# Second attention: value products in one block per two pairs, three PSUM banks for scores, one for finished groups

## The chip, the cores and the metric

The kernel runs on one core of one Trainium2 chip. The core has five engines with a queue of instructions each: TensorE (PE, matrix products into PSUM), VectorE (DVE), ScalarE (ACT), GpSimd (POOL) and SyncE (SP, which issues transfers). They run side by side and wait for one another through semaphores. The metric is the device time of one execution in microseconds (us), taken as the median of several runs. Beside them one execution was recorded by the profiler; all times inside the kernel are from that execution, counted from the start of its span.

## What is computed

The whole program is a small language model block: token levels, a first attention with relative positions, a second attention, and a layer of routed experts. Only the second attention is touched by the change:

```python
h = rmsnorm(X, norm1_w)
q = (h @ wq).reshape(B, S, N_HEADS, D_HEAD)
k = (h @ wk).reshape(B, S, N_HEADS, D_HEAD)
v = (h @ wv).reshape(B, S, N_HEADS, D_HEAD)
scores = jnp.einsum('bshd,bthd->bhst', q, k) * scale
attn = jax.nn.softmax(scores, axis=-1)
ctx = jnp.einsum('bhst,bthd->bshd', attn, v).reshape(B, S, d)
X = X + ctx @ wo
```

In this run B is 8, S is 256, D is 256, with 16 heads of 16 numbers each, so there are 128 pieces of work of one head in one batch row.

## The kernel before

`full_attention` computes scores, softmax numerator and products with the values. Its 128 heads are counted by the loops as follows. A *pair* is two heads that follow one another (64 pairs); a *group* is two pairs, four heads (32 groups); a *unit* is eight heads, four pairs (16 units), and is what the loads of Q and K come in. Q and K lie in memory as bf16 parts; twelve transfers of SyncE (`load_packed`) fetch a unit into `QK`. Loads of units 0 to 3 are issued before or at the start of the stage, and from unit 4 on SyncE waits for the place in the ring of three (`RB`) to be free and issues twelve more.

For each head TensorE makes the scores once with queries on the partitions (`scores`, line 1045, two products into bank 0 or 1 of PSUM), only so that VectorE can find each query's maximum (`reduce_max`, line 1176, into `m`). Four heads' maxima are turned by VectorE (`turn`, line 1168), moved by GpSimd in four small copies (`move`, line 1109, into one of two buffers `MR`), and written by a transfer that ScalarE issues (`max_row`, line 1130) into an extra row of the queries in `QK`. TensorE then makes the scores a second time, with keys on the partitions and the maximum already taken off through the extra row (`less_max`, line 1060, four products per pair, into banks 2 and 3 or 4 and 5). ScalarE takes the exponential of a whole pair (line 1146, into `PT`). Last, TensorE multiplies with the values (`weigh`, line 1075): a group has eight such products in the program, each is two instructions in the trace, and four of them run beside one another in 32 columns each. A finished group lies in bank 6 or 7, by its number, and is copied out (`keep_out`) by ScalarE for even groups (line 1137) and by VectorE for odd ones (line 1160).

The order is written out by hand. TensorE computes the first scores for eight pairs ahead (`LEAD`); then, for each pair x, it makes the first scores of one head of pair x + 8, `less_max` of pair x, the first scores of the other head of pair x + 8, and one half of the value products of the group before (the half with the first or the second 128 keys, by whether x is even). The eight pairs at the end have no scores to make any more. Each piece waits for what it reads and for the bank that it writes: scores of head x wait for the maximum of head x - 2, `less_max` of pair x for the exponential of pair x - 2, the value products of a group for the copy of the group two before. At the end of its queue SyncE issues eight transfers of 512 KB each with weights for the experts (`WG`, line 1030), without a wait. The stages are blocks with a barrier between them: `route` starts when every engine has come to the end of `full_attention`.

Of the kernel before, what the change touches and what calls it, by code (L numbers as in the profile page):

```python
# [10 lines left out]
ACT = mybir.ActivationFunctionType  # L11
AX = mybir.AxisListType

B, S, D = 8, 256, 256
T = B * S
H, DK = 16, 16
L = 32
E, F = 8, 512
P = 128
# [13 lines left out]
KP = SLOTS * DK  # L33
# [3 lines left out]
HG = 4  # L37
# [7 lines left out]
PADV = 32  # L45


RB = 3
# [16 lines left out]
def names(n):  # L65
    return [str(i) for i in range(n)]
# [919 lines left out]
def full_attention(nc, g, a):  # L986
# [4 lines left out]
    sem, ps = g.sem, g.ps  # L991
    (s_sc, s_max, s_mt, s_mv, s_lg, s_exp, s_pv, s_vs, s_pad) = (
        sem("fa_" + n) for n in "scores max turned moved less exp pv values pad".split())
    s_row, s_ot = ([sem("fa_" + n + k) for k in names(2)] for n in ("row", "out"))
    s_ld, QK = g.s_ld, g.QK
    HP = H // 2
    PAIRS = B * HP
# [1 line left out]
    UNITS = 2 * B  # L999
    GROUPS = B * NG  # L1000
    LEAD = HP
    BLK = 32
    BLKS = P // BLK
    LOADED = 2 * SLOTS * 16
    with ExitStack() as c:
# [6 lines left out]

        def out_of(y):
            b, grp = divmod(y, NG)
            return g.OT[:, 2 * b:2 * b + 2, grp], ps[:, 6 + y % 2, 0:S].rearrange("p (f i) -> p f i", f=2)

        with nc.Block() as block:
            @block.sync
# [13 lines left out]
            @block.tensor  # L1032
            def _(pe):
                mm = nc.tensor.matmul

                def scores(x):

                    b, h = divmod(x, H)
                    if h % UNIT == 0:
                        u = x // UNIT  # L1040
                        pe.wait_ge(s_ld[u % LOADS], (u // LOADS + 1) * LOADED)
                    if x >= 2:
                        pe.wait_ge(s_max, x - 1)
                    for half in range(2):
                        last = mm(ps[:, h % 2, half * S:(half + 1) * S], QK[0:KP, b % RB, 0, h, half * P:(half + 1) * P], QK[0:KP, b % RB, 1, h],  # L1045
                                  start=True, stop=True)
                    last.then_inc(s_sc, 1)

                def less_max(x):

                    b, hp = divmod(x, HP)
                    if x % 2 == 0:
                        q = x // 2
                        pe.wait_ge(s_row[q % 2], (q // 2 + 1) * 16)
                    if x >= 2:
                        pe.wait_ge(s_exp, x - 1)
                    for k in range(2):
                        h = 2 * hp + k
                        for jh in range(2):
                            last = mm(ps[:, 2 + 2 * (x % 2) + k, jh * S:(jh + 1) * S], QK[:, b % RB, 1, h, jh * P:(jh + 1) * P], QK[:, b % RB, 0, h],  # L1060
                                      start=True, stop=True)
                    last.then_inc(s_lg, 1)

                def weigh(y, jhs):

                    b, grp = divmod(y, NG)
                    if jhs[0] == 0:
                        if grp == 0:
                            pe.wait_ge(s_vs, b + 1)
                        pe.wait_ge(s_exp, 2 * y + 2)  # L1070
                        if y >= 2:
                            pe.wait_ge(s_ot[y % 2], y // 2)
                    for jh in jhs:
                        for k in range(HG):
                            last = mm(ps[32 * k:32 * k + PADV, 6 + y % 2, 0:S],
                                      Vs[:, b % 2, jh, HG * grp + k], PT[:, y % 2, k, jh], start=jh == 0, stop=jh == 1, skip_group_check=True)
                    if jhs[-1] == 1:
                        last.then_inc(s_pv, 1)

                for x in range(2 * LEAD):  # L1080
                    scores(x)
                    if x >= 2:
                        spin(nc, g, 4, 1)
                for x in range(PAIRS):
                    ahead = 2 * (x + LEAD)
                    if ahead < B * H:
                        scores(ahead)
                    less_max(x)
                    if ahead < B * H:
                        scores(ahead + 1)  # L1090
                    if x >= 2:
                        weigh(x // 2 - 1, (x % 2,))
                weigh(GROUPS - 1, (0, 1))

            @block.gpsimd
            def _(pool):
# [27 lines left out]
            @block.scalar  # L1124
            def _(act):
                def max_row(q):

                    b, grp = divmod(q, NG)
                    act.wait_ge(s_mv, (q + 1) * BLKS)
                    act.dma_start(QK[KP:KR, b % RB, 0, grp * HG:(grp + 1) * HG].rearrange("p h (f i) -> p (h f) i", f=2), MR[:, q % 2]  # L1130
                                  ).then_inc(s_row[q % 2], 16)

                def keep_out(y):

                    act.wait_ge(s_pv, y + 1)
                    to, src = out_of(y)
                    nc.scalar.activation(to, src, ACT.Copy).then_inc(s_ot[0], 1)

                for q in range(3):
                    max_row(q)  # L1140
                for x in range(PAIRS):
                    act.wait_ge(s_lg, x + 1)
                    y = x // 2
                    if x % 2 == 0 and y >= 2:
                        act.wait_ge(s_pv, y - 1)
                    nc.scalar.activation(PT[:, y % 2, 2 * (x % 2):2 * (x % 2) + 2], ps[:, 2 + 2 * (x % 2):4 + 2 * (x % 2)].rearrange("p k (j i) -> p k j i", j=2),  # L1146
                                         ACT.Exp, scale=QK_SCALE).then_inc(s_exp, 1)
                    if x % 2 and (x + 5) // 2 < GROUPS:
                        max_row((x + 5) // 2)
                    if x % 4 == 0 and x:  # L1150
                        keep_out((x - 4) // 2)
                keep_out(GROUPS - 2)

            @block.vector
            def _(dve):
                def keep_out(y):

                    dve.wait_ge(s_pv, y + 1)
                    to, src = out_of(y)
                    nc.vector.tensor_copy(to, src).then_inc(s_ot[1], 1)  # L1160

                def turn(q):

                    b, grp = divmod(q, NG)
# [7 lines left out]
                for x in range(B * H):  # L1172
                    b, h = divmod(x, H)
                    dve.wait_ge(s_sc, x + 1)
                    grp, k = divmod(h, HG)
                    nc.vector.reduce_max(m[:, b % 2, grp, 2 * k:2 * k + 2], ps[:, h % 2].rearrange("p (f j) -> p f j", f=2), AX.X).then_inc(s_max, 1)  # L1176
                    if x % HG == 1 and x > HG:
                        turn(x // HG - 1)
                    y = x // HG - 6
                    if x % 8 == 4 and y > 0:  # L1180
                        keep_out(y)
                turn(GROUPS - 1)
                for y in range(B * H // HG - 5, GROUPS, 2):
                    keep_out(y)


def route(nc, g, a):
# [671 lines left out]
```

## Time and profile before

| | |
|---|---|
| Median of 3 runs | 771.84 us (768.56 to 773.08) |
| Profiled execution | 769.5 us |
| Its span in the trace | 767.7 us |
| PE busy | 735.8 us (96%) |
| DVE busy | 452.9 us (59%) |
| ACT busy | 354.3 us (46%) |
| POOL busy | 192.1 us (25%) |
| Reductions of line 1176 | 128, 683 ns each |
| Exponentials of line 1146 | 64, 1024 ns each |
| Products of lines 1045, 1060, 1075 | 256, 256 and 512 |

The span is the time from the first to the last recorded instruction; the 1.8 us around it are not in the trace. Busy shares are means over a whole program of stages with different limits, so they don't tell what holds the second attention, which runs from about 302 to 412 us. A matmul's recorded duration is the time through the engine's pipeline; what a piece costs is read from one start to the next.

### The profile page before, as it was taken

What the parts mean: (1) busy time and instruction counts of PE and PEld (TensorE: products, weight loads), DVE (VectorE), ACT (ScalarE), POOL (GpSimd) and SP (SyncE); (2) the same over time, 40 slices, a digit from 0 to 9 for tenths busy, and PEclk for the clock granted to TensorE, in tenths of its full rate; (3) what the DMA queues carried; (4) which work ended last, traced back from release to release, by engine and by line L of the source; (5) the groups of instructions that cost most, each with busy time, mean ns of one, the idle gap of its engine ahead of it and who ended that gap; (6) DMA issues with size and microseconds to landing.
All of it is one profiled execution on the core that took longest, in us unless ns stands there. A gap on an engine that the chain in (4) does not pass through costs nothing. (4 is left out here: it accounts for less than half of the span.)

```text
span 767.7 us, 19039 instructions
## 1 busy us (share of the span) xinstructions
PE 735.8 (96%) x7243; PEld 568.0 (74%) x7244; DVE 452.9 (59%) x1098; ACT 354.3 (46%) x596; POOL 192.1 (25%) x294
## 2 busy tenths in 40 slices
PE   5899999999999998999998999999999999999998
PEld 2677777777668876455544874558999999999997
DVE  7777676776636555999972866512444444444442
ACT  2677777777624453577664213101433333333331
POOL 5500000000003332333320540465123222222222
PEclk9999999999999999999999989999999999999999
DMA  4500000000012445444464901124332323232322
GB/s 164 211 3 2 3 3 3 2 3 3 3 49 59 115 138 165 124 129 119 123 248 156 367 21 30 64 78 138 90 49 46 50 42 54 41 55 41 55 36 48
DMA packets 71393, 59.99 MB, mean 78 GB/s; under 512 B 7632, under 2 KB 62752, under 8 KB 71328
## 3 DMA queue, kind: packets, MB, share of 16 engines
q1 hardware_dynamic: 62896, 48.63, 20.4%
q0 software_dynamic: 7152, 9.38, 7.3%
q10 hardware_dynamic: 1280, 1.08, 0.4%
q8 instruction: 46, 0.75, 0.4%
q14 instruction: 19, 0.16, 0.1%
HBM read 35.78 MB, written 23.22 MB: 77 GB/s over the span
## 5 line engine op out<-in xcount | busy, mean ns | idle before, releaser
L1462 POOL DMA_INDIRECT out<-ex_Y,ex_to x39 | 60.6, 1553 | 167.6 <-DVE ex_Y L1776 164.6
L611 ACT ACTIVATE la_PT<-ps 128x512 f32<-128x512 f32 x128 | 69.5, 594 | 46.5 <-PE ps L512 46.1
L1176 DVE TENSOR_REDUCE fa_m<-ps 128x2 bf16<-128x512 f32 x128 | 84.2, 683 | 6.7 <-PE ps L1045 5.5
L1722 DVE TENSOR_TENSOR ex_hT<-ps,ex_sl 128x512 f32<-128x512 f32 x39 | 27.0, 692 | 99.5 <-PE ps L1547 99.5
L1146 ACT ACTIVATE fa_PT<-ps 128x1024 f32<-128x1024 f32 x64 | 65.4, 1024 | 39.9 <-PE ps L1060 39.7
L1547 PEld LDWEIGHTS ps<-ex_xT,V 128*128 128x128 f32 x640 | 74.5, 192 | 1.5 <-ACT ex_xT L1605 0.5
L1547 PE MATMUL ps<-ex_xT,V 128*128 128x128 f32 x640 | 74.8, 275 | 0.3 <-ACT ex_xT L1605 0.3
L1554 PE MATMUL ps<-WD,ex_hT 128*128 x312 | 73.8, 379 | 0.0
L1547 PEld LDWEIGHTS ps<-ex_xT,XS 128*128 128x128 f32 x608 | 70.8, 192 | 0.9
L1547 PE MATMUL ps<-ex_xT,XS 128*128 128x128 f32 x608 | 71.0, 275 | 0.0
L630 DVE TENSOR_TENSOR la_SM<-ps,la_SA 128x512 bf16<-128x512 f32 x64 | 44.2, 691 | 36.2 <-PE ps L498 18.6
L1554 PEld LDWEIGHTS ps<-WD,ex_hT 128*128 128x128 f32 x312 | 56.3, 190 | 6.1
L625 DVE CAST V<-ps 96x512 bf16<-96x512 f32 x64 | 43.4, 684 | 13.6 <-PE ps L477 13.0
L1609 ACT ACTIVATE ex_sl<-ps 128x512 f32<-128x512 f32 x39 | 23.3, 597 | 60.9 <-PE ps L1547 60.9
L1045 PE MATMUL ps<-QK 96*128 96x256 bf16 x256 | 49.6, 275 | 1.9 <-DVE fa_m L1176 1.3
L498 PE MATMUL ps<-V,ErT 96*128 96x64 bf16 x1024 | 51.1, 192 | 0.0
L495 PE MATMUL ps<-XS,OH 96*128 96x128 bf16 x512 | 49.9, 219 | 0.6 <-ACT la_PT L611 0.5
L764 POOL MEMSET pj_half<- 128x2 f32 x1 | 0.1, 105 | 181.9 <-POOLq L439 181.9
L647 DVE TENSOR_REDUCE la_m<-ps 128x4 bf16<-128x512 bf16 x64 | 43.4, 678 | 2.9 <-PE ps L505 2.8
L1045 PEld LDWEIGHTS ps<-QK 96*128 96x128 bf16 x256 | 19.2, 98 | 31.6 <-DVE fa_m L1176 22.9
L1109 POOL COPY fa_MR<-fa_MT 8x32 bf16<-8x32 bf16 x128 | 25.6, 200 | 67.7 <-issue 48.7
L498 PEld LDWEIGHTS ps<-V,ErT 96*128 96x128 bf16 x1024 | 42.4, 97 | 0.0
(260 smaller groups left out, 1407.2 us busy)
## 6 DMA issues: line engine op xcount, KB each, us to landing
QK<-qk_parts SPq DMA_DIRECT2D x192, 64.0 KB, 2.3
qk_parts<-pj_parts SPq DMA_DIRECT2D x16, 384.0 KB, 2.8
expert_in<-zfill SPq DMA_DIRECT2D x1, 5070.0 KB, 16.9
ex_XR<-expert_in SPq DMA_DIRECT2D x39, 130.0 KB, 2.1
WG<-in_e_gate SPq DMA_DIRECT2D x8, 512.0 KB, 6.8
WU<-in_e_up SPq DMA_DIRECT2D x8, 512.0 KB, 10.4
WD<-in_e_down SPq DMA_DIRECT2D x8, 512.0 KB, 10.0
out<-HS SPq DMA_DIRECT2D x3, 512.0 KB, 4.1
```

The lines of the kernel that those rows point to most:

```text
L495: mm(bank[:, :, b], g.OH3[:, w0:w0 + P], AQ[:, ch % 2, :, b, at], start=b == 0, stop=False, skip_group_check=True)
L498: last = mm(bank[:, :, :, i], g.ErT[:, w0:w0 + P], QB[:, ch % 2, :, :, k * QI + i], start=False, stop=False, skip_group_check=True)
L611: nc.scalar.activation(PT[:, n // 2 % 2, jh, n % 2], ps[:, 2 * (n % 2) + jh], ACT.Exp, scale=QK_SCALE).then_inc(s_exp[jh], 1)
L625: nc.vector.tensor_copy(QB[:, ch % 2, grp], ps[0:KP, bank].rearrange("p (h b i) -> p b i h", b=BP, h=HG)).then_inc(s_qb, 1)
L630: nc.vector.tensor_tensor(SM[:, n % 2], ps[:, 2 * (n % 2) + 1], SA[:, n % 2], ALU.max).then_inc(s_mx, 1)
L647: nc.vector.reduce_max(m[:, n % 2], XT.rearrange("p (q j) -> p q j", q=4), AX.X).then_inc(s_m, 1)
L1045: last = mm(ps[:, h % 2, half * S:(half + 1) * S], QK[0:KP, b % RB, 0, h, half * P:(half + 1) * P], QK[0:KP, b % RB, 1, h], start=True, st ...
L1146: nc.scalar.activation(PT[:, y % 2, 2 * (x % 2):2 * (x % 2) + 2], ps[:, 2 + 2 * (x % 2):4 + 2 * (x % 2)].rearrange("p k (j i) -> p k j i", ...
L1176: nc.vector.reduce_max(m[:, b % 2, grp, 2 * k:2 * k + 2], ps[:, h % 2].rearrange("p (f j) -> p f j", f=2), AX.X).then_inc(s_max, 1)
L1462: nc.gpsimd.indirect_dma_start(out=outs, out_offset=bass.IndirectOffsetOnAxis(ap=to[:, n:n + 1], axis=0), in_=Y[:, n], in_offset=None, com ...
L1547: last = mm(ps[:, 2 * k + n, f * P:(f + 1) * P], own[n][:, k, cc, f * P:(f + 1) * P], xT[:, n, cc], start=cc == 0, stop=cc == 1)
L1554: last = mm(ps[:, 5, 0:D], hT[:, n, f], flatD[:, bass.ds(e + f * D, D)], start=f == 0, stop=f == FC - 1)
```

## The change

Three edits go together. The value products of a group are made in one block of eight (sixteen in the trace) behind the second of two pairs, in place of a half behind each pair. The scores get three banks, 0, 1 and 7, used in turn, so that a head waits for the maximum three heads before. Finished groups have bank 6 alone, and ScalarE copies out all of them, right behind the value products and behind its issue of the maxima; VectorE copies none, and the value products of a group wait for the copy of the group before.

```diff
+    BANKS = (0, 1, 7)
...
         def out_of(y):
             b, grp = divmod(y, NG)
-            return g.OT[:, 2 * b:2 * b + 2, grp], ps[:, 6 + y % 2, 0:S].rearrange("p (f i) -> p f i", f=2)
+            return g.OT[:, 2 * b:2 * b + 2, grp], ps[:, 6, 0:S].rearrange("p (f i) -> p f i", f=2)
...
-                    if x >= 2:
-                        pe.wait_ge(s_max, x - 1)
+                    if x >= 3:
+                        pe.wait_ge(s_max, x - 2)
                     for half in range(2):
-                        last = mm(ps[:, h % 2, half * S:(half + 1) * S], QK[0:KP, b % RB, 0, h, half * P:(half + 1) * P], QK[0:KP, b % RB, 1, h],
+                        last = mm(ps[:, BANKS[x % 3], half * S:(half + 1) * S], QK[0:KP, b % RB, 0, h, half * P:(half + 1) * P], QK[0:KP, b % RB, 1, h],
...
-                def weigh(y, jhs):
+                def weigh(y):
...
-                    if jhs[0] == 0:
-                        if grp == 0:
-                            pe.wait_ge(s_vs, b + 1)
-                        pe.wait_ge(s_exp, 2 * y + 2)
-                        if y >= 2:
-                            pe.wait_ge(s_ot[y % 2], y // 2)
-                    for jh in jhs:
+                    if grp == 0:
+                        pe.wait_ge(s_vs, b + 1)
+                    pe.wait_ge(s_exp, 2 * y + 2)
+                    if y:
+                        pe.wait_ge(s_ot, y)
+                    for jh in range(2):
...
-                    if x >= 2:
-                        weigh(x // 2 - 1, (x % 2,))
-                weigh(GROUPS - 1, (0, 1))
+                    if x % 2 and x >= 3:
+                        weigh(x // 2 - 1)
+                weigh(GROUPS - 1)
...
-                    if x % 4 == 0 and x:
-                        keep_out((x - 4) // 2)
-                keep_out(GROUPS - 2)
+                    if x % 2 and x >= 3:
+                        keep_out((x - 3) // 2)
+                keep_out(GROUPS - 1)
...
-                    y = x // HG - 6
-                    if x % 8 == 4 and y > 0:
-                        keep_out(y)
                 turn(GROUPS - 1)
-                for y in range(B * H // HG - 5, GROUPS, 2):
-                    keep_out(y)
```

On TensorE, in the steady part of the loop, this stood before for two pairs (line 1045 is a head's first scores, 1060 is `less_max` of a pair, 1075 half a group's value products):

```order
L1045 MATMUL ps<-QK 128x256 x2
L1060 MATMUL ps<-QK 128x256 x4
L1045 MATMUL ps<-QK 128x256 x2
L1075 MATMUL ps<-fa_PT,fa_Vs 32x256 x4
L1045 MATMUL ps<-QK 128x256 x2
L1060 MATMUL ps<-QK 128x256 x4
L1045 MATMUL ps<-QK 128x256 x2
L1075 MATMUL ps<-fa_PT,fa_Vs 32x256 x4
```

In the changed kernel the same place reads as follows (lines 1046 and 1061 are the first scores and `less_max` there):

```order
L1046 MATMUL ps<-QK 128x256 x2
L1061 MATMUL ps<-QK 128x256 x4
L1046 MATMUL ps<-QK 128x256 x4
L1061 MATMUL ps<-QK 128x256 x4
L1046 MATMUL ps<-QK 128x256 x2
L1075 MATMUL ps<-fa_PT,fa_Vs 32x256 x8
```

The first half of the value products has moved behind the second pair, and the last scores of one pair are followed at once by the first scores of the next.

On ScalarE four pairs of the steady loop read like this before, with the semaphores that each row waits for (line 1146 is the exponential of a pair, 1137 the copy of a finished group, 1130 the issue of a group's maxima; `fa_pv` counts finished groups, `fa_less` pairs of scores, `fa_moved` GpSimd's moves):

```order
L1146 ACTIVATE fa_PT<-ps 128x1024 [waits fa_pv,fa_less]
L1137 ACTIVATE OT<-ps 128x2x128 [waits fa_pv]
L1146 ACTIVATE fa_PT<-ps 128x1024 [waits fa_less]
L1130 DMA QK<-fa_MR 1x8x128 [waits fa_moved]
L1146 ACTIVATE fa_PT<-ps 128x1024 [waits fa_pv,fa_less]
L1146 ACTIVATE fa_PT<-ps 128x1024 [waits fa_less]
L1130 DMA QK<-fa_MR 1x8x128 [waits fa_moved]
```

In the changed kernel two pairs read as follows, up to the next exponential (the lines are 1145, 1129 and 1136 there):

```order
L1145 ACTIVATE fa_PT<-ps 128x1024 [waits fa_pv,fa_less]
L1145 ACTIVATE fa_PT<-ps 128x1024 [waits fa_less]
L1129 DMA QK<-fa_MR 1x8x128 [waits fa_moved]
L1136 ACTIVATE OT<-ps 128x2x128 [waits fa_pv]
L1145 ACTIVATE fa_PT<-ps 128x1024 [waits fa_pv,fa_less]
```

The copy comes once for every two pairs where it came once for every four, and it now stands directly behind the issue of the maxima and ahead of the next pair's exponential.

## Rows read from the trace of the kernel before

**Rows 1.** The page, chain that ended last, share of the span by engine and line

```profile
PE 38%; DMA 1%; issue 0%; DVE 0%; ACT 0%; DVEq 0%; POOLq 0%
PE ps L1547 18%; PE ps L1554 9%; PE ps L1485 6%; PE ps L1512 3%; PE ps L1538 1%; DMA out<-ex_Y,ex_to 1%; DMA HS<-out 0%; PE ps L185 0%; DVE ex_Y L1776 0%; DVE HS L1811 0%; ACT ex_xT L1605 0%; DVEq L1413 0%; POOLq L1413 0%; POOLq L1467 0%; PE ps L1521 0%
```

**Rows 2.** Busy time in stretches: us, engines (x instructions), PEclk, DMA share, GB/s

```profile
317.85:392.41 74.56, 74.56 (x773) 41.06 (x769) 68.73 (x133) 52.34 (x61) 22.71 (x102) 1.00 0.45 130
405.00:415.00 10.00, 7.38 (x82) 3.73 (x79) 1.96 (x5) 5.09 (x7) 0.10 (x1) 1.00 0.16 46
450.00:455.00 5.00, 3.66 (x21) 3.13 (x22) 3.87 (x14) 1.11 (x3) 3.15 (x4) 0.96 0.02 3
455.00:460.00 5.00, 5.00 (x19) 3.36 (x20) 1.95 (x8) 0.30 (x1) 1.82 (x3) 0.50 0.00 0
460.00:465.00 5.00, 4.70 (x19) 2.71 (x18) 1.91 (x15) 1.58 (x2) 0.00 (x0) 0.86 0.11 31
```

**Rows 3.** Timeline of PE, two pairs: start us, us, instruction, count

```profile
344.25 0.39 PE L1045 MATMUL ps<-QK 96*128 96x256 bf16 x2
344.48 0.60 PE L1060 MATMUL ps<-QK 97*128 97x256 bf16 x4
344.92 0.38 PE L1045 MATMUL ps<-QK 96*128 96x256 bf16 x2
345.24 0.64 PE L1075 MATMUL ps<-fa_PT,fa_Vs 128*32 128x256 f32 x8
345.81 0.39 PE L1045 MATMUL ps<-QK 96*128 96x256 bf16 x2
...
347.36 0.39 PE L1045 MATMUL ps<-QK 96*128 96x256 bf16 x2
```

**Rows 4.** Timeline of VectorE while scores were made ahead

```profile
308.95 2.44 DVE L1176 TENSOR_REDUCE fa_m<-ps 128x2 bf16<-128x512 f32 x4
311.31 0.20 DVE L1168 STREAM_TRANSPOSE fa_MT<-fa_m 128x32 bf16<-128x32 bf16 x1
```

**Rows 5.** Timeline of SyncE, the whole run of loads, and its last twelve

```profile
304.84 83.02 SPq L983 DMA_DIRECT2D QK<-qk_parts  x152
...
380.28 7.58 SPq L983 DMA_DIRECT2D QK<-qk_parts  x12
```

**Rows 6.** Waits of SyncE, 303 to 395: total us, times, longest

```profile
SPq L983 <- DMA qk_parts<-pj_parts: 2.7, 1, 2.7
```

**Rows 7.** Line 983, 303 to 395: duration of an issue in ns, and landing

```profile
L983 SPq DMA_DIRECT2D QK<-qk_parts x152: 303/431/1717, 304.8 to 387.1; - x152
...
DMA to landing us min/median/max: 2.1/2.3/3.7
```

**Rows 8.** Timeline of PE: first scores of pair 60, last value block

```profile
392.41 0.39 PE L1045 MATMUL ps<-QK 96*128 96x256 bf16 x2
...
410.20 1.07 PE L1075 MATMUL ps<-fa_PT,fa_Vs 128*32 128x256 f32 x16 [0.54 <-ACT fa_PT L1146]
```

**Rows 9.** Timeline of ScalarE: two first exponentials, then the end

```profile
313.32 1.96 ACT L1146 ACTIVATE fa_PT<-ps 128x1024 f32<-128x1024 f32 x2 [12.21 <-PE ps L1060]
...
395.65 0.63 ACTq L1130 DMA_DIRECT2D QK<-fa_MR  x1
...
401.91 0.38 ACT L1137 ACTIVATE OT<-ps 128x256 f32<-128x256 f32 x1
402.18 1.03 ACT L1146 ACTIVATE fa_PT<-ps 128x1024 f32<-128x1024 f32 x1
402.40 0.63 ACTq L1130 DMA_DIRECT2D QK<-fa_MR  x1
403.13 1.02 ACT L1146 ACTIVATE fa_PT<-ps 128x1024 f32<-128x1024 f32 x1
```

**Rows 10.** Timeline of GpSimd, the last group's moves

```profile
401.38 0.99 POOL L1109 COPY fa_MR<-fa_MT 8x32 bf16<-8x32 bf16 x4 [1.15 <-DMA QK<-fa_MR]
```

**Rows 11.** Timeline of VectorE, its last copy of a finished group

```profile
411.34 0.42 DVE L1160 COPY OT<-ps 128x256 f32<-128x256 f32 x1 [3.49 <-PE ps L1075]
```

More of the change, by code:

```diff
@@ L993, in full_attention @@
         sem("fa_" + n) for n in "scores max turned moved less exp pv values pad".split())
-    s_row, s_ot = ([sem("fa_" + n + k) for k in names(2)] for n in ("row", "out"))
+    s_row, s_ot = [sem("fa_row" + k) for k in names(2)], sem("fa_out")
     s_ld, QK = g.s_ld, g.QK
@@ L1062, in less_max @@
                     last.then_inc(s_lg, 1)
-                def weigh(y, jhs):
+                def weigh(y):
                     b, grp = divmod(y, NG)
-                    if jhs[0] == 0:
-                        if grp == 0:
-                            pe.wait_ge(s_vs, b + 1)
-                        pe.wait_ge(s_exp, 2 * y + 2)
-                        if y >= 2:
-                            pe.wait_ge(s_ot[y % 2], y // 2)
-                    for jh in jhs:
+                    if grp == 0:
[4 more added lines that the diff above has]
+                    for jh in range(2):
                         for k in range(HG):
-                            last = mm(ps[32 * k:32 * k + PADV, 6 + y % 2, 0:S],
+                            last = mm(ps[32 * k:32 * k + PADV, 6, 0:S],
                                       Vs[:, b % 2, jh, HG * grp + k], PT[:, y % 2, k, jh], start=jh == 0, stop=jh == 1, skip_group_check=True)
-                    if jhs[-1] == 1:
-                        last.then_inc(s_pv, 1)
+                    last.then_inc(s_pv, 1)
                 for x in range(2 * LEAD):
@@ L1136, in keep_out @@
                     to, src = out_of(y)
-                    nc.scalar.activation(to, src, ACT.Copy).then_inc(s_ot[0], 1)
+                    nc.scalar.activation(to, src, ACT.Copy).then_inc(s_ot, 1)
                 for q in range(3):
@@ L1149, in _ @@
                         max_row((x + 5) // 2)
-                    if x % 4 == 0 and x:
-                        keep_out((x - 4) // 2)
-                keep_out(GROUPS - 2)
+                    if x % 2 and x >= 3:
+                        keep_out((x - 3) // 2)
+                keep_out(GROUPS - 1)
             @block.vector
             def _(dve):
[L1156 to L1160, printed above, removed]
                 def turn(q):
@@ L1175, in _ @@
                     grp, k = divmod(h, HG)
-                    nc.vector.reduce_max(m[:, b % 2, grp, 2 * k:2 * k + 2], ps[:, h % 2].rearrange("p (f j) -> p f j", f=2), AX.X).then_inc(s_max, 1)
+                    nc.vector.reduce_max(m[:, b % 2, grp, 2 * k:2 * k + 2], ps[:, BANKS[x % 3]].rearrange("p (f j) -> p f j", f=2), AX.X).then_inc(s_max, 1)
                     if x % HG == 1 and x > HG:
                         turn(x // HG - 1)
-                    y = x // HG - 6
-                    if x % 8 == 4 and y > 0:
-                        keep_out(y)
                 turn(GROUPS - 1)
-                for y in range(B * H // HG - 5, GROUPS, 2):
-                    keep_out(y)
 def route(nc, g, a):
```

## The prediction

> **What bounds the kernel now.** I read the chain that ended last first. It runs through TensorE (PE) and names almost nothing else; its largest lines belong to the expert stage, which the change does not touch [rows 1]. So a saving in the second attention counts if TensorE leaves that stage sooner, and then whole, since the later stages start behind a barrier and their loads are issued behind it too. Next I read the stage table. Over the steady part, 317.85 to 392.41, PE has an instruction in flight all the time (74.56 of 74.56 us), VectorE 68.73, ScalarE 52.34, at the full clock [rows 2]. But matmuls are pipelined, so I went to the timeline of one turn of the loop. A pair costs PE four pieces, start to start: first scores 0.23, the four `less_max` products 0.44, second scores 0.32, eight value products 0.57; two pairs take 347.36 - 344.25 = 3.11 us [rows 3]. Scores followed by `less_max` take 0.23, scores followed by value products 0.32: turning to the narrow 32-column products costs 0.09.
>
> VectorE is near but not the bound: with scores always ready, four reductions and one transpose took 2.44 + 0.20 = 2.64 us at most, against 3.11 [rows 4].
>
> The fourth queue is the one that is easily missed. SyncE issued all 152 loads of Q and K parts in one unbroken run of 83.02 us, 0.546 us each [rows 5]; its only wait was for the stage before, 2.7 us, never for PE or a free buffer [rows 6]. Twelve loads make a unit of four pairs: SyncE delivers one per 12 x 0.546 = 6.55 us, while PE uses one up in 2 x 3.11 = 6.2. So already now the loads are slower than their reader, and PE lives on a lead gathered at the start. At the last unit that lead is nearly gone: its twelve issues end at 380.28 + 7.58 = 387.86, landing takes 2.3 us at the median (2.1 to 3.7) [rows 5, 7], so it is there at 390.2, and PE starts pair 60, the first to need it, at 392.41 [rows 8]. 2.2 us are left.
>
> **The change, part by part.**
>
> *One block of sixteen value products in place of two of eight.* The kernel before does this once, at its end: that block lasts 1.07 us from first start to last end, the usual eight 0.64 [rows 3, 8]. Eight more in the same block thus cost 0.43 instead of 0.57 for a block of their own, and one turn to narrow products (0.09) goes. Saved per two pairs: 0.57 + 0.09 - 0.43 = 0.23 us; the loop falls to 2.88. With 27 such merges while scores are still computed this would be 6.2 us. Bounds: 0 if the products cost the same in a longer block (the 1.07 excludes it), 0.23 if nothing else holds PE.
>
> *Three banks for the scores.* In the new order two pairs run on PE without value products between, so scores come faster for a while: starts at 0, 0.67, 0.89 and 1.56 (from 0.23, 0.44, 0.22 for second scores followed by scores). A reduction takes about 0.61 (2.44 / 4). With two banks the third scores would need the first reduction done, at about 0.39 + 0.61 = 1.0 (0.39 until the scores are out [rows 3]), and wait 0.1. The third bank asks for the reduction before that. No work is added, and VectorE loses its copies (0.42 each), so its 2.64 stays under 2.88. I take 0.
>
> *One bank for finished groups, ScalarE alone copies.* A copy is 0.38 long and holds ScalarE for 402.18 - 401.91 = 0.27 [rows 9]. Its place moves: behind the issue of the row maxima (0.63), which waits for GpSimd's four moves. What is queued behind it is the next exponential, and the next value block waits for it through the single bank. Start to start an exponential takes 1.96 - 1.02 = 0.94. So ScalarE needs 2 x 0.94 + 0.27 = 2.15 of 2.88, and the issue of maxima runs beside an exponential: the one at 402.40 began inside the one of 402.18 to 403.21 [rows 9]. One copy more per four pairs then costs nothing; the cover is 0.7 us per turn.
>
> *The loads, not touched.* PE would now use a unit in 5.75 us and SyncE still needs 6.55. Ahead of pair 60 lie 25 of the merges; reaching it 25 x 0.23 = 5.8 us sooner, at 386.6, PE finds the unit missing until 390.2. So up to there the gain is 2.2 us, not 5.8 (0.8 to 2.4 with landings of 3.7 and 2.1).
>
> *The end, eight pairs without scores.* What matters there is the row of maxima for groups 29 and 31. The maxima of group 29 are turned behind the scores of pair 60, and their issue came 395.65 - 392.41 = 3.24 after these; now at 390.2 + 3.24 = 393.4. GpSimd's last moves reuse the buffer that this transfer reads, and started at 401.38, 5.73 after the issue [rows 9, 10]; this delay (small rows among the eight large gate loads) I keep, which gives 399.2. The last issue came 1.02 later, 400.2; the exponential behind it 0.73 after that, and now the copy (0.27) stands between: 401.2, against 403.13. From there to the last value block it was 410.20 - 403.13 = 7.07; now six exponentials and two copies, 6 x 0.94 + 2 x 0.27 = 6.2, and a third copy with its signal, about 0.4, on which the last block waits: 6.6. So 1.9 + 0.45 = 2.4 us sooner. Bounds: 0.2 if that landing comes no sooner than now (0.45 less the copy), about 5 if these rows land in 2.3 us. The value lies between because the gate loads are issued at the same times as before. The last copy takes 0.38 on ScalarE for 0.42 on VectorE [rows 11]: nothing.
>
> **Sum.** 769.5 - 2.4 = 767.1 for the profiled execution, which lies 2.3 under the median of the runs shown; against that median, 771.84 - 2.4 = 769.4 us. 0.5% is 3.9 us, about what a measurement of this kernel can tell from no change (its three runs span 4.5).
>
> **Rivals.**
>
> *The loads do not hold PE.* If SyncE issued at its median of 0.431 [rows 7] a unit would take 5.2 us, the full 6.2 + 0.45 would come, and the time would be 771.84 - 6.7 = 765.1. For it: the long issues (up to 1.717) might be accidents. Against: the mean over 152 includes them, and SyncE's queue is the same in both kernels. Chance 0.16.
>
> *ScalarE becomes the bound.* If issue, exponentials and copy were all serial they would take 2 x 1.02 + 0.38 + 0.63 = 3.05, the turn would shrink by only 0.06, over 27 turns 1.6 us: about 770.2, no change. Against it stands the issue inside an exponential [rows 9]. The Trainium skill (TensorEngine Tiling (Array Packing), section PSUM Bottleneck) warns of this: with the array tiled, emptying PSUM may become the limit, and both ScalarE and VectorE should do it, where the change takes VectorE off. By that rule the time would be the one of this rival; the steady row, with ScalarE at 52.34 of 74.56, does not bear it out. Chance 0.10.
>
> *The clock falls.* PE would now stand still for about 2 us at each of the last units, and again at the end. Between 455 and 460 the granted clock was 0.50, after a stretch in which PE was busy for 3.66 of 5 us [rows 2]; that is the lower level, 1.2 GHz. What is missing from the full clock in the three slices from 450 to 465 (0.04, 0.50 and 0.14 of 5 us each) makes 3.4 us, the price of such a fall. In a stretch paced by the loads PE would work 5.75 of 6.55 us, and a stretch with 7.38 of 10 busy (405 to 415) kept 1.00 [rows 2], which speaks against it. The Trainium skill (TensorE: Matmul & The Clock Gate, section Loop structure matters more than you think) says that long waits for loads between bursts of matmuls let the clock drop. If nothing hides it, one fall gives 769.4 + 3.4 = 772.8, still within 0.5%; the second decides for slower, at 776.2. Chance of that 0.10.
>
> *My forecast*, loads hold and the end gains about 2.4: 0.64, of which 0.04 lies beyond 0.5% faster, where the rows of maxima land quickly. So faster 0.16 + 0.04 = 0.20, within 0.5% 0.60 + 0.10 = 0.70, slower 0.10. The range reaches from the full saving (765.1) to the forecast with one fall of the clock (772.8): 765.0 to 773.0.
>
> **What would show it.** Right: a turn of 2.88 us in the first units; then PE waiting on first scores for QK loads, at one of units 11 to 13 and after; the SyncE run of 152 unbroken and still near 83 us; first scores of pair 60 at about 390.2; last value block near 407.8; exponentials late behind the issue of maxima, but `less_max` not waiting for them in the loop. Wrong: SyncE's run well under 80 us, a turn over 3.0 with loads there, value blocks waiting for `fa_out`, or a granted clock under 1 between 312 and 412.

## The result, and the profile after

The changed kernel takes 766.71 us (median of 20 runs, 761.18 to 770.77) against 770.0 us (20 runs, 765.38 to 773.08) for the kernel before on the same chip. The ratio is 0.9965 [0.9949, 0.9982]: 1.4 to 3.9 us faster, nearly all of it within the 0.5% named above. The 771.84 us known before was a median of three runs, 1.8 above the median of twenty. The profiled execution took 761.18 us, the lowest of its twenty, with a span of 759.3.

The timeline of TensorE (start us, duration us, instruction, count, and in brackets the idle time before it and what ended it) shows a turn in the middle, then the last two units, then the end. These rows answer to [rows 3, 8].

```profile
346.36 1.07 PE L1075 MATMUL ps<-fa_PT,fa_Vs 128*32 128x256 f32 x16
347.37 0.39 PE L1046 MATMUL ps<-QK 96*128 96x256 bf16 x2
347.60 0.60 PE L1061 MATMUL ps<-QK 97*128 97x256 bf16 x4
348.03 0.60 PE L1046 MATMUL ps<-QK 96*128 96x256 bf16 x4
348.47 0.60 PE L1061 MATMUL ps<-QK 97*128 97x256 bf16 x4
348.91 0.38 PE L1046 MATMUL ps<-QK 96*128 96x256 bf16 x2
349.22 1.07 PE L1075 MATMUL ps<-fa_PT,fa_Vs 128*32 128x256 f32 x16
...
380.43 0.39 PE L1046 MATMUL ps<-QK 96*128 96x256 bf16 x2 [1.08 <-DMA QK<-qk_parts]
...
386.26 0.39 PE L1046 MATMUL ps<-QK 96*128 96x256 bf16 x2
...
395.19 1.05 PE L1061 MATMUL ps<-QK 97*128 97x256 bf16 x8 [0.76 <-DMA QK<-fa_MR]
397.51 1.07 PE L1075 MATMUL ps<-fa_PT,fa_Vs 128*32 128x256 f32 x16 [1.27 <-ACT OT L1136]
...
403.83 1.07 PE L1075 MATMUL ps<-fa_PT,fa_Vs 128*32 128x256 f32 x16 [0.86 <-ACT OT L1136]
```

A turn is 349.22 - 346.36 = 2.86 us, where it was 3.11. At 380.43 TensorE stands 1.08 us for loads of Q and K; in the kernel before it has no such wait in this stage. Pair 60 begins at 386.26, the last value block at 403.83, 17.57 later.

The windows show the same from further off (length, busy time of PE, PEld, DVE, ACT and POOL, granted clock, DMA share, GB/s). The first is the steady part up to pair 60, as in [rows 2], the second the routing stage that follows the second attention.

```profile
316.60:386.26 69.66, 68.23 (x764) 44.78 (x762) 62.92 (x120) 53.20 (x72) 22.86 (x102) 1.00 0.45 124
...
405.65:454.79 49.14, 42.80 (x280) 35.33 (x281) 34.53 (x105) 9.05 (x17) 20.67 (x25) 1.00 0.62 212
```

TensorE is no longer busy throughout: 1.43 us of 69.66 are missing. ScalarE went up to 53.20 of 69.66 and VectorE is at 62.92. The clock stays at 1.00 through routing, where the kernel before had 0.50 from 455 to 460 [rows 2]; the change doesn't touch that stage.

SyncE's timeline answers to [rows 5], and its waits are as in [rows 6]:

```profile
303.54 80.70 SPq L983 DMA_DIRECT2D QK<-qk_parts  x152
384.28 5.11 SPq L1031 DMA_DIRECT2D WG<-in_e_gate  x8
```

The run is unbroken again, but 2.3 us shorter than 83.02, for the same 152 issues, which the change doesn't touch.

ScalarE's timeline, in the loop and at the end, answers to [rows 9]:

```profile
347.54 0.63 ACTq L1129 DMA_DIRECT2D QK<-fa_MR  x1
348.21 0.38 ACT L1136 ACTIVATE OT<-ps 128x256 f32<-128x256 f32 x1 [0.60 <-issue]
348.49 1.94 ACT L1145 ACTIVATE fa_PT<-ps 128x1024 f32<-128x1024 f32 x2
...
389.30 0.63 ACTq L1129 DMA_DIRECT2D QK<-fa_MR  x1
...
396.30 0.63 ACTq L1129 DMA_DIRECT2D QK<-fa_MR  x1
396.98 0.38 ACT L1136 ACTIVATE OT<-ps 128x256 f32<-128x256 f32 x1 [1.93 <-POOL fa_MR L1108]
397.26 1.94 ACT L1145 ACTIVATE fa_PT<-ps 128x1024 f32<-128x1024 f32 x2
```

And GpSimd's last moves, to [rows 10]:

```profile
395.29 0.99 POOL L1108 COPY fa_MR<-fa_MT 8x32 bf16<-8x32 bf16 x4 [3.16 <-DMA QK<-fa_MR]
```

In the loop the copy starts at 348.21, behind the issue of 347.54, and is over at 348.59; TensorE's next value block starts at 349.22 and doesn't wait for it. ScalarE's groups from 316.6 to 386.26 (count, busy time and mean ns, then the idle time before them and what ended it) show how little of its turn is left over:

```profile
L1145 ACT ACTIVATE fa_PT<-ps 128x1024 f32<-128x1024 f32 x48 | 46.5, 1025 | 0.8 <-PE ps L1061 0.8
L1136 ACT ACTIVATE OT<-ps 128x256 f32<-128x256 f32 x24 | 9.2, 383 | 15.8 <-POOL fa_MR L1108 13.3 <-issue 2.6
```

In each of the 24 turns ScalarE stands about 0.66 us ahead of the copy while it issues the maxima, and hardly ever waits for TensorE (0.8 us in all). So in the loop the issue doesn't run inside an exponential: it starts as the second one ends, and 53.20 + 15.8 + 0.8 us fill the whole stretch.

At the end the moves of the last group wait until the row issued at 389.30 has landed, and the copy at 396.98 stands behind the issue that follows them: that is TensorE's 1.27 at 397.51. Three of TensorE's waits from 300 to 412 bear on this (engine, line, what it waited for, total us, times, longest):

```profile
PE ps L1075 <- ACT OT L1136: 2.5, 3, 1.3
PE ps L1046 <- DMA QK<-qk_parts: 1.3, 2, 1.1
...
PE ps L1061 <- DMA QK<-fa_MR: 0.8, 1, 0.8
```

The three waits for the copy are all behind pair 60.

**Where the 8.3 us between the two profiled executions lie.** From the first scores (302.2 before, 300.95 after) to the stage's last value block and the start of the next stage, 109.88 became 104.70: 5.2 us. The next stage, routing, took 50.89 and now 49.14: 1.75, with the clock. The first scores came 1.25 earlier, and 0.14 lies in the experts. So only 5.2 can be the change, and of these 2.06 is SyncE, whose last issue of Q and K started 84.92 us after the first scores before and 82.86 after. What remains, 3.1, agrees with 1.4 to 3.9 from the timed runs.

### The profile page after: what moved, and what is told of

Read it like the earlier page. It is cut to its first block and busy times, and to the rows that moved or that the text cites. A ratio compares the mean times of both kernels' runs of the same rounds, so it can differ in the third digit from the quotient of the medians.

```text
span 759.3 us, 19040 instructions
## 1 busy us (share of the span) xinstructions
PE 725.5 (96%) x7243; PEld 571.0 (75%) x7244; DVE 445.1 (59%) x1082; ACT 355.8 (47%) x612; POOL 191.9 (25%) x294
## 3 DMA queue, kind: packets, MB, share of 16 engines
q10 hardware_dynamic: 1280, 1.08, 0.5%
## 5 line engine op out<-in xcount | busy, mean ns | idle before, releaser
L1169 DVE TENSOR_REDUCE fa_m<-ps 128x2 bf16<-128x512 f32 x128 | 82.2, 678 | 7.6 <-PE ps L1046 7.6
L1145 ACT ACTIVATE fa_PT<-ps 128x1024 f32<-128x1024 f32 x64 | 62.0, 1027 | 13.5 <-POOL fa_MR L1108 12.2
L1046 PE MATMUL ps<-QK 96*128 96x256 bf16 x256 | 44.7, 274 | 2.5 <-DMA QK<-qk_parts 1.3
L1441 POOL DMA_INDIRECT expert_in<-XS,ex_pidx x32 | 31.0, 969 | 40.2 <-DVE ex_pidx L1697 24.9
```

Of the source, the lines that this page charges most:

```text
L1046: last = mm(ps[:, BANKS[x % 3], half * S:(half + 1) * S], QK[0:KP, b % RB, 0, h, half * P:(half + 1) * P], QK[0:KP, b % RB, 1, h], start=T ...
```

## Experiments

All stages are counted from the stage's first scores. The numbers are differences of rows of each kernel's timeline; the ratios are against the kernel before on the same chip. "Last load" is the start of SyncE's last issue of Q and K, "end" the time from pair 60's first scores to the last value block, "stage" the time to the first product of the routing stage, "routing" from there to the first product of the experts.

| kernel | ratio [95%] | last load | pair 60 | end | stage | routing |
|---|---|---|---|---|---|---|
| before | | 84.92 | 90.21 | 17.80 | 109.88 | 50.89 |
| changed | 0.9965 [0.9949, 0.9982] | 82.86 | 85.31 | 17.57 | 104.70 | 49.14 |
| changed, again | 0.9984 [0.9958, 1.0010] | 85.08 | 87.36 | 17.36 | 106.53 | 49.14 |
| changed, loads early | 0.9967 [0.9944, 0.9991] | 80.38 | 83.93 | 17.62 | 103.37 | 51.26 |
| before, loads early | 1.0051 [1.0027, 1.0075] | 82.42 | 91.02 | 17.61 | 110.52 | 51.27 |
| changed, two score banks | 1.0022 [0.9996, 1.0048] | 86.70 | 91.62 | 17.60 | 111.04 | 49.80 |
| changed, halves not merged | 1.0037 [1.0018, 1.0055] | 84.69 | 92.15 | 18.31 | 112.28 | 51.28 |
| changed, gate loads wait | 1.0027 [1.0000, 1.0053] | 83.85 | 86.33 | 15.54 | 104.34 | 55.56 |
| changed, gate loads in routing | 0.9918 [0.9889, 0.9946] | 85.06 | 87.64 | 15.54 | 105.00 | 51.27 |
| the same, copy first | 0.9926 [0.9900, 0.9953] | 83.80 | 86.37 | 15.32 | 103.50 | 49.14 |
| the same, 15 loads early | 0.9890 [0.9858, 0.9921] | 77.64 | 83.62 | 15.32 | 100.75 | 52.94 |
| before, gate loads in routing | 1.0009 [0.9986, 1.0031] | 82.80 | 90.21 | 16.35 | 108.44 | 50.89 |

**The changed kernel again**, no edit, to see how far one execution can be trusted.

> The changed kernel once more, for a second profile. My theory (the loads of Q and K hold TensorE back in the last units): SyncE's 152 issues take 79 to 84 us, TensorE waits for QK loads at two to four first scores from unit 11 on, the turn elsewhere is 2.86 us, and first scores of pair 60 come within 0.5 us behind the landing of the last unit, so that the difference between two executions in SyncE's run is the difference in this time. Time 0.995 to 0.998 of before. Rival (SyncE's shorter run in the first profile, 80.7 against 83.0, was made by the change): again at or under 81 us.

SyncE's timeline, then TensorE's at pair 60:

```profile
304.25 82.94 SPq L983 DMA_DIRECT2D QK<-qk_parts  x152
```

```profile
389.03 0.39 PE L1046 MATMUL ps<-QK 96*128 96x256 bf16 x2
```

The same 152 issues took 82.94 us here and 80.70 in the first profile. Pair 60 follows them: 87.36 after the first scores in place of 85.31, 2.28 us after the start of the last issue (2.45 in the first profile). This execution has SyncE's run of the kernel before, so it is the one to compare: pair 60 gains 90.21 - 87.36 = 2.85, the stage 109.88 - 106.53 = 3.35. The twelve times of this set alone don't tell the kernel from the one before (0.9984, with 1 inside the interval); the last part of this section shows what spreads them.

**The loads taken out of TensorE's way.** 30 of the 152 issues, up to nearly all of unit 5, went into the stage before, fourteen at a step in place of eight, in both kernels (`load_ahead` issues the same transfers by their number):

```diff
-                        b, part = divmod(t - 2, 3)
-                        sp.wait_ge(s_st[b], 32)
-                        for half in range(2):
-                            load_packed(g, sp, 2 * b + half, range(2 * part, 2 * part + 2))
+                        load_ahead(g, sp, range((t - 2) * AHEAD, (t - 1) * AHEAD))
...
-                for u in range(4, UNITS):
+                for u in range(2 * RB, UNITS):
```

> The changed kernel with the loads of units 4 and 5 issued one stage earlier, in pauses of SyncE, so that SyncE's lead grows by some 13 us; the same 192 loads in all. My theory: no wait for QK loads in the second attention, all 24 turns up to pair 60 at 2.86 us, first scores of pair 60 some 83.6 us after the first scores of all (85.3 in the profile of the changed kernel, 90.2 before); and since the gate loads are now through before the end, the maxima's rows land in 2 to 3 us and the last value block comes 15 to 16 us after first scores of pair 60 in place of 17.6. Together 4 to 6 us less than the changed kernel: 0.988 to 0.991 of before. Rival (ScalarE with its copy behind the maxima is what holds the loop): time as the changed kernel, 0.995 to 0.998, with the same waits at other places.

> The kernel before with the loads of units 4 and 5 issued one stage earlier, the same edit. My theory: the loop of before is paced by TensorE's own order (1.55 us a pair) and never waited for loads, so the time up to first scores of pair 60 stays at 90.2 us after the first of all; only the end gains about 1 us from gate loads that are through earlier: 0.997 to 1.000 of before. Rival (early loads help whatever the order, by less contention): as many us as the changed kernel gains by them, 0.992 to 0.995.

In the changed kernel TensorE's waits from 304 to 388 were

```profile
PE ps L1061 <- PEq L740: 3.4, 1, 3.4
PE ps L1061 <- DVE fa_m L1184: 0.4, 2, 0.2
PE ps L1076 <- ACT fa_PT L1160: 0.2, 1, 0.2
```

without one for loads (line 1061 is the first scores in this kernel, and the 3.4 lie ahead of its first one). Pair 60 came at 83.93: 6.28 us sooner than before, which is the whole of 25 merges at 0.25. In the kernel before the same edit moved pair 60 from 90.21 to 91.02, so there the loads held nothing. That settles it: loads take back about 3.4 of 6.3 us when SyncE's run is 83 us long. Neither time came as expected: the changed kernel's is the same as without the early loads, and the kernel before became slower (1.0051). SyncE's timeline of the changed kernel shows one reason:

```profile
295.36 7.68 SPq L999 DMA_DIRECT2D QK<-qk_parts  x14
303.08 1.02 SPq L751 DMA_DIRECT2D qk_parts<-pj_parts  x2
```

The last store of the stage before stands behind fourteen loads, and was issued at 303.08 in place of 300.1. The first scores came at 304.55, against 300.95 and 301.68 in the two profiles of the changed kernel; in the kernel before they came at 304.26 for 302.20. After the wait of 3.4 the granted clock was down for a while (0.66 is the mean of the window):

```profile
306.00:311.00 5.00, 5.00 (x24) 2.55 (x22) 4.87 (x10) 0.00 (x0) 0.85 (x5) 0.66 0.28 80
```

Routing took 51.26 and 51.27 in the two, with a lower clock too, as shown below. The end was expected at 15 to 16 us in the changed kernel, with the gate loads through earlier, and was 17.62: their issue began 3.1 us ahead of pair 60 (385.40 for 388.48) in place of 2.0.

**Two banks for the scores**, the merged block kept:

```diff
-    BANKS = (0, 1, 7)
+    BANKS = (0, 1)
...
-                    if x >= 3:
-                        pe.wait_ge(s_max, x - 2)
+                    if x >= 2:
+                        pe.wait_ge(s_max, x - 1)
...
```

> The changed kernel with two banks for the scores in place of three (0 and 1 in turn, a head waits for the maximum two before); all else as changed. My theory after the first profiles: the third bank carries the merge, since the third scores of a turn come 0.89 us after the first and need the first reduction, which starts 0.4 us late and lasts 0.69: the turn is about 3.1 us, as before, TensorE waits for the maxima, and pair 60 is reached 90 us after the first scores, as before; time 0.998 to 1.003. What my prediction wrote (a wait of 0.1 per turn) would give a turn of 2.96 and 87.5 us. Rival (the third bank does nothing): a turn of 2.86.

TensorE's timeline, a turn:

```profile
343.51 0.39 PE L1046 MATMUL ps<-QK 96*128 96x256 bf16 x2
...
344.18 0.90 PE L1046 MATMUL ps<-QK 96*128 96x256 bf16 x4
344.91 0.60 PE L1061 MATMUL ps<-QK 97*128 97x256 bf16 x4
...
346.67 0.39 PE L1046 MATMUL ps<-QK 96*128 96x256 bf16 x2
```

and VectorE's beside it:

```profile
343.94 1.35 DVE L1169 TENSOR_REDUCE fa_m<-ps 128x2 bf16<-128x512 f32 x2 [0.53 <-PE ps L1046]
```

The four products of line 1046 take 0.90 where they take 0.60 with three banks: the third scores of the turn come 0.30 late, since the first reduction starts only at 343.94 and is over some 0.69 later. The turn is 346.67 - 343.51 = 3.16, more than the 3.11 before. Without the third bank the merge is worth nothing, and TensorE has no wait for loads.

**The halves not merged**, with the three banks and ScalarE's copies kept:

```diff
...
-                    if x % 2 and x >= 3:
-                        weigh(x // 2 - 1)
-                weigh(GROUPS - 1)
+                    if x >= 2:
+                        weigh(x // 2 - 1, (x % 2,))
+                weigh(GROUPS - 1, (0, 1))
```

> The changed kernel without the merge: half of a group's value products behind each pair, as before, but three banks for scores, one for finished groups, and ScalarE copying all. My theory: the gain in the loop is the merge's; with halves a pair costs TensorE 0.23 + 0.44 + 0.32 + 0.57 as before, 3.1 us a turn, and the single bank can only add to it (up to 0.05 a turn): 90 to 91.5 us to pair 60, time 1.000 to 1.005. Rival (three banks, or VectorE free of copies, bring the gain): a turn under 3.0.

ScalarE's timeline, one copy, then TensorE's, two first halves of a group:

```profile
343.65 0.38 ACT L1138 ACTIVATE OT<-ps 128x256 f32<-128x256 f32 x1 [0.26 <-issue]
```

```profile
344.18 0.64 PE L1076 MATMUL ps<-fa_PT,fa_Vs 128*32 128x256 f32 x8
...
347.62 0.64 PE L1076 MATMUL ps<-fa_PT,fa_Vs 128*32 128x256 f32 x8 [0.26 <-ACT OT L1138]
```

Pair 60 came at 92.15, 1.94 later than before and later than the 91.5 expected at most. The first half of a group waits for the copy of the group before, which stands behind the issue of maxima. Only 0.5 us up to pair 60 are waits by name, since TensorE's recorded durations cover most of such a delay, but the starts show it: 344.18 is 0.15 behind the copy's end, and 22 of the 25 first halves up to pair 60 start 0.14 or 0.15 behind the end of a copy. Against the 0.31 that lay between second scores and value products in the kernel before, the 25 are late by 2.5 us in all, which covers the 1.94. What the halves lose here is thus the single bank's doing. So neither half of the change gains alone: 111.04 and 112.28 for the stage against 109.88 before, and together 104.70 to 106.53.

**The gate loads.** The prediction kept the delay of the last rows of maxima "because the gate loads are issued at the same times". First these eight loads were made to wait until TensorE has finished `less_max` of 63 of the 64 pairs, then they were moved into the routing stage, behind the other expert weights:

```diff
+                sp.wait_ge(s_lg, PAIRS - 1)
                 for e in range(E):
                     sp.dma_start(g.WG[:, e], a["e_gate"][e].rearrange("(c p) f -> p c f", p=P)).then_inc(g.s_w, 16)
```

```diff
-                for e in range(E):
-                    sp.dma_start(g.WG[:, e], a["e_gate"][e].rearrange("(c p) f -> p c f", p=P)).then_inc(g.s_w, 16)
...
                 for e in range(E):
                     for o, i in ((g.WU, "e_up"), (g.WD, "e_down")):
                         sp.dma_start(o[:, e], a[i][e].rearrange("(c p) f -> p c f", p=P)).then_inc(g.s_w, 16)
+                for e in range(E):
+                    sp.dma_start(g.WG[:, e], a["e_gate"][e].rearrange("(c p) f -> p c f", p=P)).then_inc(g.s_w, 16)
```

> The changed kernel with the eight gate loads held back until the last but one pair's scores are made, so that they no longer run beside the last rows of maxima; nothing else. My theory: waits for QK loads in the last units stay, but the rows of maxima land 2 to 3 us after their issue in place of 4 to 6, and from first scores of pair 60 to the last value block it takes 15 to 16 us in place of 17.6: 1.5 to 2.5 us less than the changed kernel, 0.992 to 0.995 of before, unless the later gate loads delay those of the next stage. Rival (the rows land late for the four moves of GpSimd, not for the gate loads): 17.6 us as now.

> The changed kernel with the eight gate loads moved behind all other loads of the next stage, so that they run neither beside the last rows of maxima nor ahead of the next stage's own loads. My theory: from first scores of pair 60 to the last value block 15.5 us, as where they were held back (15.54 there, 17.4 to 17.6 in the changed kernel), and the next stage takes its 49.1 us and not the 55.6 that it took there: 2 us less than the changed kernel, 0.993 to 0.996 of before. Rival (the gate loads, late, hold the experts or the next stage): time as the changed kernel or above.

In both the end fell from 17.57 to 15.54. GpSimd's timeline with the loads in the routing stage:

```profile
394.83 0.99 POOL L1106 COPY fa_MR<-fa_MT 8x32 bf16<-8x32 bf16 x4 [0.43 <-POOL fa_MR L1106]
```

The last moves no longer wait for a row to land; they wait for the moves before. That is the delay the prediction carried over. With a wait the ratio was 1.0027, where 0.992 to 0.995 was expected: routing took 55.56, at a mean granted clock of 0.91. There the routing weights are issued right behind the gate loads, and TensorE waited for one of them:

```profile
PE ps L1233 <- DMA rt_rw<-in_rw: 2.7, 1, 2.7
```

Moved behind all others the gate loads cost nothing that can be seen, and the ratio fell to 0.9918, below the 0.993 expected at best, its interval just below that of the changed kernel.

**The copy ahead of the issue of maxima**, with the gate loads in routing:

```diff
-                    if x % 2 and (x + 5) // 2 < GROUPS:
-                        max_row((x + 5) // 2)
                     if x % 2 and x >= 3:
                         keep_out((x - 3) // 2)
+                    if x % 2 and (x + 5) // 2 < GROUPS:
+                        max_row((x + 5) // 2)
```

> The same, and ScalarE's copy of a finished group put ahead of its issue of the maxima. My theory: in the loop nothing changes (2.86 a turn, the copy has 0.6 us to spare); at the end value blocks no longer wait for a copy that stands behind an issue which waits for GpSimd, worth 0 to 0.7 us: 0.992 to 0.996 of before. Rival (the maxima, now behind a copy that waits for the value products, come late and hold less_max): slower than with the gate loads moved alone, with waits for the row transfer.

The end went from 15.54 to 15.32, and the time is the same (0.9926 for 0.9918, the intervals overlap). Up to pair 60 nothing changed that SyncE's last load doesn't explain: 2.57 us behind its start, as 2.58 with the copy second, and TensorE still waits 2.5 us for loads. The turn is 2.86 as before, while ScalarE's group of exponentials shows idle time that the changed kernel's didn't have:

```profile
L1143 ACT ACTIVATE fa_PT<-ps 128x1024 f32<-128x1024 f32 x48 | 46.5, 1021 | 11.8 <-PE ps L1059 11.3 <-issue 0.5
```

So with ScalarE waiting 11.3 us for TensorE the turn is no shorter than with 0.8: ScalarE was full in the changed kernel, but it wasn't the bound.

**All of it, with fifteen loads early** (eleven at a step in place of eight):

> Changed kernel with the gate loads moved to the routing stage, the copy ahead of the issue of maxima, and 15 more of the Q and K loads (11 per step in place of 8) issued in the stage before. If loads hold TensorE at the last units, 15 fewer of them at 0.546 us give 8 us of lead, TensorE waits for no load, pair 60 comes 84 us after the first scores instead of 86.4, and the stage takes about 101 us. If the loads put early delay the last store of the stage before, the first scores come about 1 us later than 302 and half of that is lost. Time: 0.989 to 0.992 of the kernel before, against 0.9926 for the same kernel without the early loads; 0.993 or more would say that the early loads give nothing.

Pair 60 came at 83.62 and the stage took 100.75, 9.1 less than before. The first scores came at 303.19, 1.0 later than before, after a wait of 1.3 for loads, the only one for loads. The time is 760.7 us, 0.989 [0.9858, 0.9921], the fastest kernel of this study, though its interval overlaps those of the last two. The profiled execution took 765.63: routing 52.94, at a granted clock of 0.91, and what follows 306.9, together 4.3 more than in the profile before, so that 3.9 of the 9.1 us show in its own time.

**The gate loads moved in the kernel before:**

> The kernel before with one edit: the eight gate loads are issued in the routing stage, behind the other expert weights. If the gate loads delay the rows of maxima in whatever order the value products are made, the last value block comes about 16 us after the first scores of pair 60 instead of 17.80, the stage is about 2 us shorter than 109.88, and the time is 0.996 to 0.998 of the kernel before. If the gain of the moved gate loads needs the changed kernel's copies on ScalarE, the last block stays at 17.5 or more and the ratio is 1.000 within 0.002.

The end fell to 16.35 and the stage by 1.44, so the gate loads delay the rows whatever the order of the value products. Between the two profiled executions the time followed (769.5 to 768.31), with routing (50.89) and the experts as long as before. The timed ones didn't show the 0.996 to 0.998 that was expected: 1.0009 [0.9986, 1.0031], which allows a gain of at most 1.1 us. The next part gives a reason that is likely, not shown.

**Where 4 us come and go without any edit.** Two of the kernels above have the same routing stage word for word. Its windows, first with the copy second and then with the copy first:

```profile
405.89:457.17 51.28, 44.98 (x281) 36.84 (x281) 34.53 (x105) 9.05 (x17) 20.72 (x25) 0.94 0.82 285
```

```profile
405.91:455.05 49.14, 42.81 (x280) 35.34 (x281) 34.52 (x105) 9.05 (x17) 20.73 (x25) 1.00 0.86 297
```

and the first products of the experts behind it, in the same order:

```profile
457.17 3.75 PE L1473 MATMUL ps<-V,SG 128*128 128x512 f32 x4 [0.30 <-PEq L1187]
```

```profile
455.05 1.95 PE L1473 MATMUL ps<-V,SG 128*128 128x512 f32 x4 [0.30 <-PEq L1187]
```

In one execution the clock was down to 1.2 GHz (a granted 0.50) at the end of routing and at the first expert products, in the other it wasn't. Routing is 2.14 us longer for it, all in TensorE's busy time (44.98 for 42.81), and what follows, span less start, takes 763.9 - 457.17 = 306.7 against 759.4 - 455.05 = 304.35: 4.5 us in all, more than the change brings. The twelve times of the repeated kernel spread to match: seven lie from 763.6 to 765.7, five from 769.6 to 770.5, and none between. The mean granted clock of each execution is on record: 0.987 to 0.991 in the five, 0.991 to 0.998 in the seven.

That gives a way to compare like with like. Among executions with a mean clock of 0.993 or more, the repeated kernel's median is 764.4 us (6 of 12) and that of the kernel before 767.7 (21 of 29): 3.3 us, as the stage said, where all executions together showed 0.9984. The kernel before with its gate loads moved has 767.34 (4 of 12) against 768.15 (10 of 17); that only a third of its executions kept such a clock is the likely reason why its gain didn't show. Whether an edit changes how often the clock falls, twelve executions can't tell.

## Why the prediction was right, and where it was not

Forecast were 769.4 us and no change beyond 0.5%; measured were 766.71 and a ratio of 0.9965. Of the difference of 2.7 us, 1.8 is the median it started from. Its gain was 2.4 us; measured are 2.7 (1.4 to 3.9), and 3.35 in the stage of the second profile, where SyncE's run was as long as before. Pair 60 came at 386.26 and the last value block at 403.83, where 390.2 and 407.8 were named: 1.25 us of that is the start of the stage, 2.06 SyncE's shorter run, both of that execution, and the rest the landing, as said below.

- **The merged block.** Predicted 0.23 a turn, 2.88; measured 0.25 and 2.86. Right.
- **Loads hold TensorE.** Right in kind, against the first rival: TensorE waits for them from unit 12 on, counted from 0 (0.22 at 367.69, 1.08 at 380.43), and 2.8 us in all in the second profile, but not in the kernel before, and with some of them issued early pair 60 comes 6.28 us sooner in place of 2.85. The price was mis-sized: the step that failed adds a landing of 2.3 to the end of the last issue, 387.86, for 390.2. The profile counts landing from the start of an issue, and the last one started 0.74 before its end; pair 60 follows that start by 2.3 to 2.6 us in the five profiles in which TensorE waits for this load. So the gain up to pair 60 is 2.85 with SyncE's run as long as before, not 2.2.
- **SyncE's run as a constant.** The prediction took 83.02 us for granted, since its queue didn't change. The same kernel showed 80.70 and 82.94. In the first profile this gave 2 us more, which isn't the change's.
- **The third bank at nothing.** Right for the kernel as changed: TensorE waits for the reductions only at the start. But that they would wait 0.1 with two banks was wrong: they wait 0.30, since the reduction starts 0.43 after the scores and lasts 0.69 on its own, where the prediction took 0.39 and the 0.61 of reductions in a row. The bank that was given no value carries the whole gain of the merge.
- **ScalarE's copies hidden.** Right in the outcome, wrong in the reason. The copy costs the loop nothing, so the rival of a bound ScalarE fell: all waits of TensorE for a copy lie behind pair 60, and placing the copy first left the turn at 2.86 and moved only the end, by 0.2. But the prediction hid the issue of maxima inside an exponential, from one row at the end of the stage, and counted 0.7 us of cover a turn. In the loop the issue held ScalarE for 0.66 a turn and nothing was left over, so that the turn stayed at TensorE's 2.86 was partly luck. Of its signs of being wrong one did come: value blocks waited for `fa_out`, three times, 2.5 us in all, where it had allowed 0.4 for the last. The Trainium skill (TensorEngine Tiling (Array Packing), section PSUM Bottleneck) would share the emptying of PSUM between ScalarE and VectorE. The loop didn't need that, with ScalarE alone and no wait of TensorE for it; at the end it did wait 2.5 us for copies, part of it for an issue that stood ahead of one.
- **The end.** Right: the row of group 29 issued 3.04 after pair 60 (3.2 forecast), the last moves 5.99 behind it (5.73), the last issue 10.04 (10.0) and its exponential 11.00 (11.0) after pair 60, the last value block 17.57 (17.6). That the gate loads cause the delay was assumed; three kernels with these loads moved showed it.
- **The clock.** It was a rival for slower, as a fall caused by TensorE's new waits, at 3.4 us. No fall lay between 312 and 412 in the two profiles of the changed kernel. The fall that was priced at 3.4 cost the routing of the kernel before 1.75 (50.89 for 49.14). What the prediction missed is that the fall behind the stage, which it read as part of the kernel before, is there in some executions and not in others, and is as large as the whole change.

## What to carry to other kernels

When a loop that is bound by TensorE gets shorter, compare its turn with the mean time at which a queue issues what the turn uses up, and find the one place where the lead runs out; here 3.4 of 6.3 us ended there. Edits that gain nothing alone can be one edit: here the longer block of products freed time only with a third bank for the burst of scores ahead of it. An engine that nobody waits for can still be full: count what holds its queue as well as its busy time. And before reading a few microseconds from two profiles, subtract stage by stage, and look for stages that neither edit touched.

## What the runs showed of the hardware

- Transfers of one queue take a different time to issue in each execution: 152 alike took 80.70, 82.94, 83.02 and 84.54 us, with the median issue at 0.43 and single ones above 1.5.
- A small row of maxima, issued at 389.30 as the last of eight transfers of 512 KB went out (384.28 to 389.39), held its buffer for 5.99 us (to 395.29); with those transfers moved away, the next user of the buffer no longer waited for it.
- An issue of 0.63 us on ScalarE's queue kept ScalarE idle for 0.66 us a turn (15.8 us in 24) where it came behind the exponentials; the copy behind it started only when it was over (348.21 behind 347.54 + 0.63).
- The granted clock fell to 0.50 in the same piece of program in some executions and not in others; four products of 512 columns took 3.75 us in place of 1.95.
